# The opening of a graph-attention kernel: plain block products for V of the first two pairs

## The edit

V of pairs 0 and 1 becomes eight plain block products (plain_product), in a new function opening() that stands in place of half(0, 0) and half(0, 1) and takes with it Y of pairs 2 and 3 and the attention product of pair 0. The sums of x blocks of pairs 0 and 1 are no longer made. All low parts of wq and wk are made by VectorE (GpSimd had those of wk's chunks 2 and 3), the M stage works chunk by chunk for three chunks and block row by block row for the last, and all of wk is loaded from ScalarE's queue. GpSimd makes the sums of W during the opening; four plain blocks of W are split before. The warm-up has 13 matmuls in place of 9. Some buffers get other places in memory. Waits are counted anew. The diff, cut to its core:

```diff
-WARM_UP = 9
+WARM_UP = 13
...
-        v_lo = [sb(f"v_lo{s}", [P, 2 * d], F32R) for s in range(2)]
+        v_lo1 = sb("v_lo1", [P, 2 * d], F32R)
         x_in = [sb(f"x_in{s}", [P, 2, d]) for s in range(2)]
+        v_lo = [sb("v_lo0", [P, 2 * d], F32R), v_lo1]
+        p_hi, p_lo = sb("p_hi", [P, 2, nodes], F32R), sb("p_lo", [P, 2, nodes], F32R)
+        squares = [sb("squares0", [P, d])]
         vt = [sb(f"vt{s}", [P, 3, HALF]) for s in range(2)]
-        squares = sb("squares", [P, 2, d])
+        squares += [sb("squares1", [P, d])]
         x_in += [sb(f"x_in{s}", [P, 2, d]) for s in range(2, 4)]
-        p_hi, p_lo = sb("p_hi", [P, 2, nodes], F32R), sb("p_lo", [P, 2, nodes], F32R)
 
...
+        PLAIN_W = ((S1, 1, 2), (A22, 2, 2), (A11, 1, 1), (A12, 2, 1))
+        LATER_W = (S2, S3, S4, S1, A22)
...
             for o in range(chunks):
                 sp.dma_start(wqt_raw[:, o, :], wqt[:, o, :]).then_inc(wqk_loaded[o], 16)
-                if o >= 2:
-                    sp.dma_start(wkt_raw[:, o, :], wkt[:, o, :]).then_inc(wqk_loaded[o], 16)
+
...
-            sp.wait_ge(wqk_split, chunks + 2)
-            sp.wait_ge(wk_lo_done, chunks - 2)
+            sp.wait_ge(wqk_split, 2 * chunks)
...
+            def plain_product(q, fused, b, f):
+
+                nodes_of = slice(q * P, (q + 1) * P)
+                block_at = ((A11, A12), (A21, A22))[b][f]
+                left = xo_hi[0][:, block_at, :, nodes_of], xo_lo[0][:, block_at, :, nodes_of]
+                place = plain_places(q, fused)[f]
+                if fused:
+                    cols = slice(0, HALF + P) if b == 0 else slice(P, BANK)
+                    to = (v_a, v_c)[b][:, 0:HALF + P]
+                else:
+                    cols, to = slice(P, P + HALF), v_b[:, b * HALF:(b + 1) * HALF]
+                return product(to, left, (wy_hi[:, place, :, cols], wy_lo[:, place, :, cols]), f == 0)
+
...
+            def opening():
+
+                pe.wait_ge(m_split, 4)
+                pe.wait_ge(mt_done, 4)
+                pe.wait_ge(plain_w2_lo, 2)
+                plain_product(0, False, 0, 0)
+                plain_product(0, False, 0, 1).then_inc(v_done, 1)
+                plain_product(0, False, 1, 0).then_inc(v_done, 1)
+                plain_product(0, False, 1, 1).then_inc(v_done, 1)
+                pe.wait_ge(plain_w1_lo, 2)
+                pe.wait_ge(first_y_lo, 4)
+                plain_product(0, True, 0, 0).then_inc(v_done, 1)
+                early_y(0, A11)
+                plain_product(0, True, 0, 1).then_inc(v_done, 1)
+                early_y(0, S2)
+                plain_product(0, True, 1, 0).then_inc(v_done, 1)
+                early_y(0, S1)
+                plain_product(0, True, 1, 1).then_inc(v_done, 1)
+                early_y(0, S3)
+
+                pe.wait_ge(plain_v_lo, 2)
+                plain_product(1, True, 0, 0)
+                early_y(0, A12)
+                plain_product(1, True, 0, 1).then_inc(v_done, 1)
+                early_y(0, A22)
+                pe.wait_ge(masked_done, 1)
+                pe.wait_ge(plain_v_lo, 3)
+                plain_product(1, True, 1, 0).then_inc(v_done, 1)
+                early_y(0, S4)
+                plain_product(1, True, 1, 1).then_inc(v_done, 1)
+                attend(0, 0)
+                early_y(1, A11)
+                plain_product(1, False, 0, 0).then_inc(v_done, 1)
+                early_y(1, S2)
+                plain_product(1, False, 0, 1).then_inc(v_done, 1)
+                early_y(1, S1)
+                plain_product(1, False, 1, 0).then_inc(v_done, 1)
+                early_y(1, S3)
+                plain_product(1, False, 1, 1).then_inc(v_done, 1)
+                early_y(1, A12)
+                early_y(1, A22)
+                early_y(1, S4)
...
-            for o in range(2):
+            for o in range(chunks - 1):
...
+            o = chunks - 1
             for i in range(chunks):
-                for o in range(2, chunks):
-                    if i == 0:
-                        pe.wait_ge(wq_hi_done, o + 1)
-                        pe.wait_ge(wk_hi_done, o + 1)
-                    m_product(wq_hi, wk_hi, o, i)
-                for o in range(2, chunks):
-                    if i == 0:
-                        pe.wait_ge(wqk_split, o + 3)
-                    m_product(wq_lo, wk_hi, o, i)
-                    if i == 0:
-                        pe.wait_ge(wk_lo_done, o - 1)
-                    last = m_product(wq_hi, wk_lo, o, i, last=o == chunks - 1)
-                last.then_inc(m_done, 1)
+                if i == 0:
+                    pe.wait_ge(wq_hi_done, chunks)
+                    pe.wait_ge(wk_hi_done, chunks)
+                m_product(wq_hi, wk_hi, o, i)
+                if i == 0:
+                    pe.wait_ge(wqk_split, 2 * chunks - 1)
+                m_product(wq_lo, wk_hi, o, i)
+                if i == 0:
+                    pe.wait_ge(wqk_split, 2 * chunks)
+                m_product(wq_hi, wk_lo, o, i, last=True).then_inc(m_done, 1)
...
                 first_step(j)
-            for k in range(4):
+            opening()
+            for k in range(2, 4):
                 half(0, k)
             for r in range(1, rounds - 1):
...
-                if o < 2:
-                    dve.wait_ge(wk_hi_done, o + 1)
-                    low(wk_lo[:, o, :], wkt_raw[:, o, :], wk_hi[:, o, :]).then_inc(wqk_split, 1)
+                dve.wait_ge(wk_hi_done, o + 1)
+                low(wk_lo[:, o, :], wkt_raw[:, o, :], wk_hi[:, o, :]).then_inc(wqk_split, 1)
...
-            first_x_sum(4, 0, 3, ALU.add, 0)
-            first_x(0, slice(A11, A11 + 1), slice(1, 2), 1)
-            first_x(0, slice(A21, A21 + 1), slice(0, 1), 2)
-            first_x_sum(5, 4, 1, ALU.subtract, 1)
-            first_x_sum(6, 1, 0, ALU.subtract, 0)
-            first_x(1, slice(A11, A11 + 1), slice(1, 2), 1)
-            first_x(1, slice(A21, A21 + 1), slice(0, 1), 2)
-            first_x_sum(7, 2, 5, ALU.subtract, 2)
             for pp in range(2):
-                first_x(pp, slice(A12, A22 + 1), slice(2, 4), 3)
-            first_x(0, slice(S1, S4), slice(4, 7), 4)
+                first_x(pp, slice(A11, S1), slice(1, 4), 1)
+                first_x(pp, slice(A21, A21 + 1), slice(0, 1), 2)
             m_lo_of(A11, m_block(1, 1), 1)
             m_lo_of(S3, m_block(1, 2), 1)
+            m_lo_of(A12, m_block(2, 1), 2)
+            m_lo_of(S4, m_block(2, 2), 2)
             dve.wait_ge(m_copied, 1)
             m_sum(m_t1, mt[:, m_t3, :, :], m_block(1, 1))
-            m_lo_of(A12, m_block(2, 1), 2)
-            m_lo_of(S4, m_block(2, 2), 2)
             dve.wait_ge(mt_done, 1)
             m_sum(m_t2, m_block(2, 2), mt[:, m_t1, :, :])
-            dve.wait_ge(w_hi_done, 1)
-            low(w_place(wy_lo, wr_lo, A11), w_block(A11), w_place(wy_hi, wr_hi, A11)).then_inc(w_b11_lo, 1)
             dve.wait_ge(mt_done, 2)
             m_sum(m_t4, m_block(2, 1), mt[:, m_t2, :, :])
             m_sum(m_t3, m_block(2, 2), mt[:, m_t3, :, :])
-            first_x(1, slice(S1, S4), slice(4, 7), 4)
-            x_lo_part(0, 2, A11, A12, 1, x_lo_a)
-            first_c11_c21(0)
+            for nth in range(2, 4):
+                plain_w_low(nth)
+            for nth in range(2):
+                first_y_low(0, nth)
             m_lo_of(S2, mt[:, m_t2, :, :], 4)
...
-            for o in range(2, chunks):
-                pool.wait_ge(wqk_loaded[o], 32)
-                pool.wait_ge(wk_hi_done, o + 1)
-                low(wk_lo[:, o, :], wkt_raw[:, o, :], wk_hi[:, o, :]).then_inc(wk_lo_done, 1)
...
+            for nth in range(2):
+                place, h, g = PLAIN_W[nth]
+                pool.wait_ge(plain_w_hi, nth + 1)
+                low(wy_lo[:, place, :, P:P + HALF], block_of(w_raw, h, g), wy_hi[:, place, :, P:P + HALF]
+                    ).then_inc(plain_w2_lo, 1)
             for k in range(2, 4):
                 s1_s3(0, k)
                 s2_s4(0, k)
             edges_here(0, 0)
             keep(0, 0)
-            for k in PRODUCTS[1:]:
-                pool.wait_ge(w_hi_done, NTH[k])
-                low(w_place(wy_lo, wr_lo, k), w_block(k), w_place(wy_hi, wr_hi, k)).then_inc(w_lo_done, 1)
-            pool.wait_ge(exponent_set, 1)
+            w_sum(S1, block_of(w_raw, 1, 2), block_of(w_raw, 1, 1), 0)
+            w_sum(S2, block_of(w_raw, 2, 2), wt[:, S1 - A22, :, :], 1)
+            edges_here(0, 1)
+            keep(0, 1)
+            w_sum(S3, block_of(w_raw, 2, 2), block_of(w_raw, 1, 2), 0)
+            w_sum(A22, block_of(w_raw, 2, 1), wt[:, S2 - A22, :, :], 2)
+            w_low(S2)
             s1_s3(0, 4)
             s2_s4(0, 4)
-            for pp in range(2):
-                pool.wait_ge(x_lo_s[pp], 2)
+            y_diff(0, 2)
+            w_low(S3)
+            w_low(S4)
+            y_lo_first_slot(0, 2)
             x_lo_part(0, 4, S1, S4, 2)
             s1_s3(0, 5)
             s2_s4(0, 5)
+            y_lo_second_slot(0, 2)
```

(230 more changed lines are left out.)

293 lines of the change are left out of this document (117 added, 176 removed).

## The computation

```python
output = jnp.einsum('bni,io->bno', feature, weight)
q = jnp.einsum('bni,io->bno', feature, wq)
k = jnp.einsum('bni,io->bno', feature, wk)
alpha = jnp.einsum('bno,bmo->bnm', q, k)
alpha = jnp.maximum(alpha, 0.0) * (graph != 0).astype(alpha.dtype)
alpha = jax.nn.softmax(alpha, axis=1)
x = _layernorm(x + jnp.einsum('bnm,bmo->bno', alpha, output))
```

## Baseline

| what | value |
|---|---|
| time, median of 3 runs | 148.16 us (146.46 to 148.76) |
| the profiled execution: its span on the slowest core | 147.4 us |
| spans of the 8 cores in it | 140.4 to 147.4 us |
| busy share PE / DVE / ACT / POOL | 86% / 81% / 59% / 60% |
| chain that ended last, by engine | PE 64%, DVE 18%, DMA 8%, SPq 3% |
| cast of the last row chunk of wk starts | 16.74 us |
| last matmul of the M stage starts | 25.23 us |
| first matmul of first_step / of half(0, 0) starts | 32.20 / 45.66 us |
| granted TensorE clock, 20 to 25 / 30 to 35 / 40 to 65 us | 0.66 / 0.52 / 1.00 |

### One profiled run, no edit

One profiled execution on the slowest core, in us unless ns is written; L12 is line 12 of the kernel. 1 busy time (PEld: TensorE's weight loads), 2 busy tenths in 40 slices (PEclk: granted clock), 3 DMA queues, 4 the chain that ended last, 5 costly groups with the idle time before them and its releaser, 6 DMA issues.

```text
span 147.4 us, 2365 instructions; the slowest of 8 cores (140.4 to 147.4 us)
## 1 busy us (share of the span) xinstructions
PE 126.1 (86%) x747; PEld 113.1 (77%) x747; DVE 119.8 (81%) x259; ACT 86.7 (59%) x219; POOL 88.4 (60%) x101
## 2 busy tenths in 40 slices
PE   6499679029999947999999999999999999999930
PEld 2077366027789937999999999999999999999910
DVE  0073399999998999989987988997993788799971
ACT  4040257209477654185369859858846779969740
POOL 0004379999622597999957698652613258631981
PEclk9999978955999999999999999999999999999998
DMA  3799986000004310566301462062128108026064
GB/s 39 158 293 160 285 248 275 0 0 4 0 0 142 90 57 0 126 231 192 132 0 38 147 231 69 24 201 86 38 87 255 54 0 285 0 73 216 0 245 185
DMA packets 8412, 17.19 MB, mean 117 GB/s; under 512 B 720, under 2 KB 2000, under 8 KB 8400
## 3 DMA queue, kind: packets, MB, share of 16 engines
q1 hardware_dynamic: 7968, 16.26, 36.7%
q10 hardware_dynamic: 432, 0.79, 1.5%
HBM read 12.85 MB, written 4.19 MB: 116 GB/s over the span
## 4 chain that ended last, share of the span: by engine, by line
PE 64%; DVE 18%; DMA 8%; SPq 3%; issue 3%; ACT 1%; POOLq 1%; POOL 0%; ACTq 0%
PE banks L390 57%; DVE xo_lo L1128 8%; DMA wkt_raw<-in_wkt 8%; PE banks L586 6%; DVE wy_lo L1128 2%; DVE m_lo L1128 2%; SPq L331 2%; DVE raw L1372 2%; SPq L333 1%; DVE wq_lo L1128 1%; PE banks L598 1%; DVE x_in L1493 1%; POOLq L80 1%; DVE vt L1131 1%; DVE yt L1131 1%
## 5 line engine op out<-in xcount | busy, mean ns | idle before, releaser
L390 PE MATMUL banks<-xo_hi,m_hi 128*128 128x256 f32 (+1 forms) x100 | 31.1, 311 | 9.4 <-DVE m_lo L1128 6.6
L390 PE MATMUL banks<-xo_lo,m_hi 128*128 128x256 f32 (+1 forms) x100 | 30.7, 307 | 0.0
L390 PE MATMUL banks<-xo_hi,m_lo 128*128 128x256 f32 (+1 forms) x100 | 30.5, 305 | 0.0
L390 PEld LDWEIGHTS banks<-xo_hi,m_hi 128*128 128x128 f32 x100 | 19.3, 193 | 11.4 <-DVE xo_lo L1128 10.0
L390 PE MATMUL banks<-wy_hi,xo_hi 128*128 128x384 f32 x64 | 21.6, 337 | 0.0
L390 PE MATMUL banks<-wy_hi,xo_lo 128*128 128x384 f32 x64 | 21.5, 336 | 0.0
L390 PE MATMUL banks<-wy_lo,xo_hi 128*128 128x384 f32 x64 | 21.4, 335 | 0.0
L390 PEld LDWEIGHTS banks<-xo_lo,m_hi 128*128 128x128 f32 x100 | 19.4, 194 | 0.9
L390 PEld LDWEIGHTS banks<-xo_hi,m_lo 128*128 128x128 f32 x100 | 19.4, 194 | 0.9
L1575 POOL TENSOR_TENSOR wy_lo<-yt,wy_hi 128x384 fp32r<-128x384 f32 (+2 forms) x9 | 9.3, 1034 | 14.6 <-ACT wy_hi L797 6.4
L1131 DVE TENSOR_TENSOR vt<-banks,vt 128x256 f32<-128x256 f32 x35 | 14.6, 417 | 3.5 <-PE banks L390 2.4
(11 more groups left out here) (168 smaller groups left out, 350.0 us busy)
## 6 DMA issues: line engine op xcount, KB each, us to landing
x_in<-in_x SPq DMA_DIRECT2D x8, 512.0 KB, 4.4
raw<-in_xt SPq DMA_DIRECT2D x6, 512.0 KB, 4.1
out_y<-x_in SPq DMA_DIRECT2D x6, 512.0 KB, 3.1
wqt_raw<-in_wqt SPq DMA_DIRECT2D x4, 256.0 KB, 7.8
w_raw<-in_w SPq DMA_DIRECT2D x2, 512.0 KB, 13.1
adj_in<-in_adjt SPq DMA_DIRECT2D x8, 128.0 KB, 2.7
out_y<-x_in SPq DMA_DIRECT2D x3, 256.0 KB, 2.6
wkt_raw<-in_wkt ACTq DMA_DIRECT2D x2, 256.0 KB, 7.4
```

The lines of the kernel that those rows point to most:

```text
L390: last = nc.tensor.matmul(to, lt[:, c, :], rt[:, c, :], start=opens and c == n == 0, stop=c == 1 and n == 2, skip_group_check=not opens)
```

## Timing with the edit

The edit saved 3.7% of the run time.

The changed kernel took 142.42 us (median of 4 runs, 141.77 to 149.83). The ratio to the kernel before is 0.9628, 95% interval 0.9536 to 0.9719: of 148.16 us that is 5.5 us less (4.2 to 6.9).

The account below looks back on a forecast made before the run. VectorE bounds the opening, TensorE is full from about 70 us; 5.6 (wait) + 3.0 (M) - 1.4 (products) = 7.2 us, with 3 us of clock 10.2 us; 148.2 - 10.2 = 138.0 us, range 133.5 to 142.5.

Parts of the forecast that it names:

- the sum: Whole kernel: 5.6 + 3.0 - 1.4 = 7.2 us, with 3 us for the clock 10.2 us, from 148.2 to 138.0 us.
- Main cause of the gain: Ahead of first_step: VectorE's x sums and splits go, GpSimd's work beside them moves later; TensorE's 6.6 us wait becomes about 1.
- M done 3 us sooner: M stage: chunk 2 is multiplied before chunk 3 lands, twelve matmuls instead of two dozen follow the last wk chunk; 3 us.
- The half-speed start of first_step: Start of first_step: with the pause before it short, its half clock may go; 3 us for that and the clock in M.
- 1.4 us more of TensorE for eight products: V of two pairs: eight plain products where there were seven, 7.0 us against 6.3 us each, 1.4 us more of TensorE.
- new waits in the opening cancel the old 2.7 us: opening(): waits from GpSimd's list and hand-overs to ScalarE and VectorE cancel the 2.7 us wait behind VectorE in half(0, 0).
- the danger: opening() and half(0, 2): GpSimd's list or hand-overs holding TensorE some 13 us more would give 151 us; slower 0.03.

## Review

### Why the prediction was right and where it was wrong

The prediction was 138.0 us, 10.2 us less; the kernel gained 5.5 us. It is faster, as forecast, but by about half as much. It gains because first_step starts 10.1 us sooner; it gains less than forecast because GpSimd's list of work is late in the opening, where 4.7 us are given back, and because the sum started from an execution that was long for the kernel before.

**Main cause of the gain: right.** The prediction said that VectorE holds up the start of first_step, by sums of x and their splits and by GpSimd working at the same time, and that this goes. TensorE's wait there fell from 6.6 to 1.2 us, and first_step starts 10.1 us sooner on the slowest cores. With the sums of pair 0 and their splits put back on VectorE alone, first_step started 1.9 us later; with the sums of pair 1 and of W put back on GpSimd too, it started at 28.7 us, as late as before (28.4), though M ended 3.2 us sooner than before, and the kernel took 146.95 and 149.57 us. So without clearing VectorE's and GpSimd's work out of this stretch nothing is gained, and most of that is GpSimd's: four of VectorE's splits took 6.76 us beside GpSimd and 2.49 us without it. With it cleared, M's earlier end counts as well: as means of the eight cores, first_step starts 8.5 us sooner, 4.5 us of it by the shorter gap behind M and 4.0 us by M.

The Trainium skill, "SBUF — State Buffer", section "Who interferes with whom", says that a VectorE instruction with two inputs in SBUF contends with a GpSimd instruction that reads SBUF, and that one with a single input there does not. The trace agrees. In the changed kernel GpSimd is busy from 23.8 us on. VectorE's sums of M, with one input from the banks (PSUM), then take 0.67 us each, against 0.62 for M's low parts, which have one too and ran before. The splits of W, with both inputs in SBUF, take 1.21 us each, against 0.68 for a split of wk of the same size while GpSimd was idle. VectorE, then GpSimd (start us, us):

```profile
17.58 0.68 DVE L1215 TENSOR_TENSOR wk_lo<-wkt_raw,wk_hi 128x512 fp32r<-128x512 f32 x1
...
21.30 2.48 DVE L1215 TENSOR_TENSOR m_lo<-banks,m_hi 128x512 fp32r<-128x512 f32 x4
...
24.41 2.01 DVE L1443 TENSOR_TENSOR mt<-banks,mt 128x512 f32<-128x512 f32 x3
26.34 2.42 DVE L1215 TENSOR_TENSOR wy_lo<-w_raw,wy_hi 128x512 fp32r<-128x512 f32 x2
```

```profile
23.80 2.56 POOL L1680 TENSOR_TENSOR wy_lo<-w_raw,wy_hi 128x512 fp32r<-128x512 f32 x2 [22.98 <-ACT wy_hi L1023]
26.33 0.72 POOL L1686 TENSOR_TENSOR wqt_raw<-wqt_raw 128x256 f32<-128x256 f32 x1
27.03 1.19 POOL L1687 TENSOR_TENSOR wqt_raw<-wqt_raw 128x256 f32<-128x256 f32 x1
```

**M done 3 us sooner: right in size, and for a part of it in its reason.** M's last matmul starts 4.0 us sooner (mean of eight cores). About 1 us of it is wk's last chunk, which came sooner in that execution (cast at 13.7 us against 14.7; in the other executions profiled with the same loads at 12.7 to 15.5). The prediction gave the order of the chunks as the reason, as only twelve matmuls follow the last chunk in place of two dozen. With the old order put back it took 6.2 us from the cast of that chunk to M's last matmul on the four cores that stood before the chunk; with the new order it took 4.2 us on the three cores whose chunk came late. So the order gives 2.0 us there, but first_step gets only 0.5 to 0.9 us of them (6.4 to 6.5 us from the cast, against 5.6 to 5.9). In the kernel before it took 6.9 to 7.7 us from the cast to M's last matmul on four cores, and 8.5 to 9.5 us on the four where TensorE then ran at half speed (0.43 us a matmul in place of 0.23). With a warm-up of 9 in place of 13, M began at half speed, and yet took 4.2 us from the cast on six cores, as with 13. How the rest divides stays open, and as the 28.7 us above shows, an early M is worth nothing while VectorE is late.

**The half-speed start of first_step: right.** First_step took 13.5 us before and 11.3 after, with the granted clock at 1.00. That is 2.2 of the 3 us that the sum had for this and for the clock in M.

**1.4 us more of TensorE for eight products: right.** A plain product of 256 columns took 0.71 us (33.41 to 34.12 us in the trace), and there are two more of them.

**The step that failed: that new waits in the opening cancel the old 2.7 us.** By the sum, the stretch from the end of first_step to the attention product of pair 1 had to grow by the 1.4 us of the added products alone. It grew by 4.7 us (35.3 to 40.0 us). The old wait of 2.7 us did go. In its place came one wait of 3.1 us ahead of V of pair 2, the same on all eight cores, 1.5 us of half-speed matmuls behind it, and, as the remainder, some 1.4 us of shorter pauses, none over 0.6 us on the slowest core. Behind the old wait the clock had not fallen: it was granted at 1.00 from 40 to 65 us.

The prediction had named GpSimd's list as the danger but gave it no term of its own. That list now holds W's four sums (5.8 us) ahead of the x sums of pair 5, and in it GpSimd stands idle for 2.7 us, waiting for a block of Y. It reaches those sums at 58.6 us, 2.5 us sooner than in the kernel before, while TensorE is 12.3 us ahead of the kernel before when the opening starts. With these sums moved into the stretch where GpSimd was idle, the wait was 0.9 to 1.0 us, the clock stayed at 1.00, and the spans of the cores with a granted clock above 0.9 were another 2.5 us shorter on average. With ScalarE's order changed alone, TensorE waited 3.3 us for GpSimd a little later, and no gain showed. So GpSimd's late list is shown as the cause of most of the 3.3 us by which this stretch missed the sum; the shorter pauses are not explained.

**A second, smaller fault: the sum was read from the slowest core of one execution.** Its wait of 6.6 us was 2.4 to 8.2 us on the other cores, and its span, 147.4 us, is long for the kernel before, whose slowest cores took 144.7 to 146.6 us in five other executions and 147.4 us in a sixth; the 140.0 us of the changed kernel are not (140.5 and 140.8 us in two others). The two profiled spans differ by 7.4 us, the timed runs by 5.5, so 1.9 of the 4.7 us by which the gain fell short lie here. Up to the end of first_step the profiled gain, 12.3 us, was even above the 11.6 of the sum.

### What to carry to other kernels

When work is moved from a stretch that bounds the start into a later one, write out the receiving engine's list in order, with its idle times, and date the one item that the next stage needs; GpSimd was busy for 58% of the span here, and its list was still 3 us late. Rows with two SBUF inputs on VectorE should be priced with and without GpSimd beside them. The wait that let the clock fall cost half as much again here (1.5 us behind 3.1).

### What was not expected of the hardware

GpSimd's work made VectorE's own rows beside it more than twice as long: 3.58 against 1.55 us for four sums and 6.76 against 2.49 us for four splits. TensorE's clock fell behind a pause of 3.1 us in the opening (matmuls of 384 columns 0.32 us apart in place of 0.173, granted clock 0.57 from 63 to 67 us). It did not fall behind the pause of 0.94 us that was left with pair 5's sums made earlier, nor behind the 2.7 us of the kernel before (granted clock 1.00 both times).
